# A gated attention and mixture-of-experts block: 16 units of the experts taken from the counts of three groups, beside the last group's routing

### What does this kernel compute?

```python
x = x + jnp.tanh(g_xattn[0]) * _L0_xattn_ref(_layernorm(x, axis=-1), ctx_1024, L0_xattn_Wq, ...)
x = x + jnp.tanh(g_ffn[0]) * _L0_ffn_ref(_layernorm(x, axis=-1), L0_ffn_gate_w, L0_ffn_w1, L0_ffn_w2, L0_ffn_w3)

def _L0_ffn_ref(x, gate_w, w1, w2, w3):
    ...
    logits = xf @ gate_w.T
    tw, ti = jax.lax.top_k(logits, TOPK)          # TOPK = 2 of E = 8
    tw = jax.nn.softmax(tw, axis=-1)
    cw = jnp.zeros((T, E), dtype=xf.dtype).at[jnp.arange(T)[:, None], ti].add(tw)
    out = jnp.zeros_like(xf)
    for e in range(E):
        h = jax.nn.silu(xf @ w1[e].T) * (xf @ w3[e].T)      # H = 352
        out = out + cw[:, e:e + 1] * (h @ w2[e].T)
    return out.reshape(B, S, D)
```

### What does the change do?

The expert sweep is cut in two parts. The first 16 units (EARLY) are whole units of 256 rows, found from the counts of the first three groups; their table is made on VectorE after the first 16 steps of attention. These units need no padding and no row of a later group. They begin when attention's last step is through; the last group's second choice stands before them, and its counting, its filling and its 16 row stores are spread over the steps of the first eight units. The table of the other 55 units is made in pieces after units 2 to 8, the padding is written after unit 8's loads, and SyncE waits for the table, all rows and the padding before unit 16. The expert sweep writes 16 units out as straight code, not 8. The down projection's weights are loaded after the loads of unit 1. `y_out`, `meta`, `share_of`, `y_index` and `y_sent` have eight slots, not four.

```diff
@@ -49,6 +49,10 @@
 ROW = D + 4
 TRASH = TOPK * TOKENS
 UNITS = (TOPK * TOKENS + E * (UNIT - 1)) // UNIT
+
+EARLY_GROUPS = 3
+EARLY = (EARLY_GROUPS * RG * P * TOPK - E * (UNIT - 1) + UNIT - 1) // UNIT // 8 * 8
+LATER = UNITS - EARLY
 BELOW_ALL = -3e38
 MAGIC = 0x5F3759DF
...
@@ -227,10 +232,12 @@
             def __init__(self, units, unroll, peeled):
                 self.units, self.unroll, self.peeled = units, unroll, peeled
 
-            def __call__(self, eng, lag, step):
+            def __call__(self, eng, lag, step, between=None):
                 assert lag <= self.peeled * self.unroll
                 for m in range(self.peeled * self.unroll):
                     step(m // self.unroll, m % self.unroll)
+                if between is not None:
+                    between()
                 with eng.Fori(self.peeled, self.units // self.unroll) as i:
                     for j in range(self.unroll):
                         step(i, j)
...
+        experts, combine = Sweep(UNITS, UNROLL3, 2), Sweep(GROUPS, UNROLL4, 1)
 
         past = lambda m, first: not isinstance(m, int) or m >= first
...
@@ -301,16 +310,26 @@
             attend(sp, 0, operand_step)
 
 
-            sp.wait_ge(scores_done, STEPS)
-            sp.wait_ge(av_done, STEPS)
-            sp.dma_start(w2_sb[:, :], w2).then_inc(w2_loaded, 16)
-
-            sp.wait_ge(pads_ready, 1)
-            for e in range(E):
-                row = sp.value_load(first_pad[0:1, e:e + 1], min_val=e * REGION, max_val=e * REGION + TOKENS)
-                sp.dma_start(sorted_rows[bass.ds(row, UNIT), :], pads[e * UNIT:(e + 1) * UNIT, :]).then_inc(padded, 16)
-
-            sp.wait_ge(table_ready, 1)
+            for s in range(2):
+                sp.wait_ge(op_loaded[s], STEPS // 2 * (1 + QUAD) * 16)
+            sp.wait_ge(early_ready, 1)
+            for s in range(2):
+                sp.wait_ge(scattered[s], (EARLY_GROUPS + 1 - s) // 2 * RG * TOPK * 16)
+
+            def load_weights_late():
+                sp.dma_start(w2_sb[:, :], w2).then_inc(w2_loaded, 16)
+
+            def write_pads():
+                sp.wait_ge(pads_ready, 1)
+                for e in range(E):
+                    row = sp.value_load(first_pad[0:1, e:e + 1], min_val=e * REGION, max_val=e * REGION + TOKENS)
+                    sp.dma_start(sorted_rows[bass.ds(row, UNIT), :], pads[e * UNIT:(e + 1) * UNIT, :]).then_inc(padded, 16)
+
+            def wait_for_rows():
+                sp.wait_ge(table_ready, 1)
+                for s in range(2):
+                    sp.wait_ge(scattered[s], RGROUPS // 2 * RG * TOPK * 16)
+                sp.wait_ge(padded, (E + 1) * 16)
 
             def unit_step(i, j):
                 t, s = i * UNROLL3 + j, j % 4
@@ -321,18 +340,17 @@
                     sp.wait_ge(rest_ready, t - 3)
                 sp.dma_start(w_in[s][:, :], w13[bass.ds(weight, P), :]).then_inc(w_loaded[s], 16)
 
-                if isinstance(i, int) and t == 0:
-                    for h in range(2):
-                        sp.wait_ge(scattered[h], RGROUPS // 2 * RG * TOPK * 16)
-                    sp.wait_ge(padded, (E + 1) * 16)
-
                 if experts.reached(i, j, 4):
                     sp.wait_ge(row_rest, t - 3)
                 sp.dma_start(row_in[s][:, :, :], sorted_rows[bass.ds(row, UNIT), :].rearrange("(h p) c -> p h c", p=P)).then_inc(row_loaded[s], 16)
-
-            experts(sp, 0, unit_step)
-            for s in range(4):
-                sp.wait_ge(y_sent[s], (UNITS + 3 - s) // 4 * 2 * 16)
+                if isinstance(i, int) and t == 1:
+                    load_weights_late()
+                if isinstance(i, int) and t == 8:
+                    write_pads()
+
+            experts(sp, 0, unit_step, wait_for_rows)
+            for s in range(8):
+                sp.wait_ge(y_sent[s], (UNITS + 7 - s) // 8 * 2 * 16)
 
             def y_step(i, j):
...
             pool.wait_ge(blocks_cleared, 4)
 
+            def send_rows(g, s, part, quarters=range(2)):
+
+                if quarters[0] == 0 and part == 0:
+                    pool.wait_ge(rows_ready, g + 1)
+                if quarters[0] == 0 and part % 2 == 0:
+                    pool.wait_ge(rows_copied, 2 * g + 1 + part // 2)
+                    carry_wait()
+                for q in quarters:
+                    for k in range(TOPK):
+                        pool.indirect_dma_start(sorted_rows, bass.IndirectOffsetOnAxis(ap=index[s][:, k, 2 * part + q:2 * part + q + 1], axis=0),
+                                                rows[s][:, 2 * part + q, :], None).then_inc(scattered[s], 16)
+
+            def invert_std(g, s):
+
+                pool.wait_ge(mv2_ready, g + 1)
+                pool.tensor_tensor(rstd2[s][:, :], mv2[s][:, :, 1], minus_half[:, :], ALU.pow).then_inc(rstd2_ready, 1)
+
             def attend_step(i, j):
                 m = i * UNROLL2 + j
                 g = group_of(i, j, AT_PLACE)
-                if g is not None:
-                    s = group_slot(j, AT_PLACE)
-                    pool.wait_ge(mv2_ready, g + 1)
-                    pool.tensor_tensor(rstd2[s][:, :], mv2[s][:, :, 1], minus_half[:, :], ALU.pow).then_inc(rstd2_ready, 1)
+                if g is not None and not (isinstance(g, int) and g == RGROUPS - 1):
+                    invert_std(g, group_slot(j, AT_PLACE))
+                if isinstance(m, int) and m == STEPS + 2:
+                    invert_std(RGROUPS - 1, (RGROUPS - 1) % 2)
                 if attend.live(i, j, 1):
                     n, s = m - 1, (j - 1) % 2
 
...
-                    g, s = i * (UNROLL2 // 4) + (j - AT_SEND) // 4, group_slot(j, AT_SEND)
-                    if part == 0:
-                        pool.wait_ge(rows_ready, g + 1)
-                    if part % 2 == 0:
-                        pool.wait_ge(rows_copied, 2 * g + 1 + part // 2)
-                        carry_wait()
-                    for q in range(2 * part, 2 * part + 2):
-                        for k in range(TOPK):
-                            pool.indirect_dma_start(sorted_rows, bass.IndirectOffsetOnAxis(ap=index[s][:, k, q:q + 1], axis=0),
-                                                    rows[s][:, q, :], None).then_inc(scattered[s], 16)
-
-            attend(pool, AT_SEND + 3, attend_step)
+                    send_rows(i * (UNROLL2 // 4) + (j - AT_SEND) // 4, group_slot(j, AT_SEND), part)
+
+            attend(pool, AT_SEND - 1, attend_step)
 
             def send_step(i, j):
-                if not experts.live(i, j, 4):
-                    return
-                t, s = i * UNROLL3 + j - 4, (j - 4) % 4
-                pool.wait_ge(y_ready, t + 1)
-                carry_wait()
-                for h in range(2):
-                    pool.indirect_dma_start(expert_out, bass.IndirectOffsetOnAxis(ap=y_index[s][:, h:h + 1], axis=0),
-                                            y_out[s][:, h, :], None).then_inc(y_sent[s], 16)
+                t = i * UNROLL3 + j
+                if experts.live(i, j, 4):
+                    u, s = t - 4, (j - 4) % 8
+                    pool.wait_ge(y_ready, u + 1)
+                    carry_wait()
+                    for h in range(2):
+                        pool.indirect_dma_start(expert_out, bass.IndirectOffsetOnAxis(ap=y_index[s][:, h:h + 1], axis=0),
+                                                y_out[s][:, h, :], None).then_inc(y_sent[s], 16)
+                if isinstance(i, int) and t < 8:
+                    send_rows(RGROUPS - 1, (RGROUPS - 1) % 2, t // 2, range(t % 2, t % 2 + 1))
 
             experts(pool, 4, send_step)
...
@@ -592,72 +620,133 @@
...
+            def early_table():
+
+                unit = const(C_UNIT, EARLY)
+                room = early_room[:, :].rearrange("p (k t e) -> p k t e", k=2, e=E + 1)
+                unit_f = room[:, :, :, E]
+                dve.drain()
+                whole_units(0)
+                total = add_up()
+                dve.tensor_scalar(skip[:, :], tiles_of[:, :], -float(UNIT), float(REGION), ALU.mult, ALU.add)
+                dve.tensor_scalar(begun_upto[:, 1:E + 1], total[:, :], float(EARLY), None, ALU.min)
+                dve.memset(begun_upto[:, 0:1], 0.0)
+                dve.memset(begun[:, E:E + 1], 0.0)
+                dve.drain()
+                dve.tensor_tensor(begun[:, 0:E], begun_upto[:, 1:E + 1], begun_upto[:, 0:E], ALU.subtract)
+                find_units(unit, EARLY, total, room[:, 0, :, 0:E], room[:, 1, :, 0:E], unit_f)
+                dve.drain()
+                write_units(unit, 0, EARLY, unit_f)
+                dve.tensor_copy(unit_row[:, 0:EARLY], unit_f[0:1, 1, :]).then_inc(early_ready, 1)
+
+            def later_table(t):
+
+                unit = const(C_UNIT, LATER)
+                passed = table_room[:, 0:LATER * E].rearrange("p (t e) -> p t e", e=E)
+                skipped = table_room[:, LATER * E:2 * LATER * E].rearrange("p (t e) -> p t e", e=E)
+                if t == 2:
```

(164 more changed lines are left out.)

87 lines of the change are left out of this document (40 added, 47 removed).

### What did one profiled run look like?

How to read it: one execution, slowest core, us unless ns; L and a number is a source line. 1 busy time by engine, 2 the same in 40 slices (tenths; PEclk the granted TensorE clock), 3 DMA queues, 4 the chain that set the end, 5 groups by cost and what they waited for, 6 DMA issues and landing times.

```text
span 734.0 us, 22951 instructions
## 1 busy us (share of the span) xinstructions
PE 584.4 (80%) x7453; PEld 485.0 (66%) x7454; DVE 484.5 (66%) x1563; ACT 377.5 (51%) x833; POOL 412.1 (56%) x399
## 2 busy tenths in 40 slices
PE   2988868989898897989830089999999999999500
PEld 1655636666566575656520089999999999999500
DVE  3244324788887878688763067777777777777365
ACT  2343435657574655556421056666666666666300
POOL 4566620124776748385866626666666666666500
PEclk9999978999999989899975579999999999999855
DMA  5233311111121212121134166655566665654199
GB/s 159 58 116 105 112 44 41 36 39 53 61 83 62 66 62 68 53 68 61 43 123 123 55 199 174 171 172 171 171 171 171 171 171 171 171 171 119 41 363 320
DMA packets 78250, 87.81 MB, mean 120 GB/s; under 512 B 10977, under 2 KB 62306, under 8 KB 77890
## 3 DMA queue, kind: packets, MB, share of 16 engines
q1 hardware_dynamic: 61090, 64.67, 30.0%
q0 software_dynamic: 8640, 17.97, 7.3%
q10 hardware_dynamic: 8448, 4.20, 1.9%
HBM read 56.25 MB, written 24.31 MB: 110 GB/s over the span
## 4 chain that ended last, share of the span: by engine, by line
PE 63%; DVE 12%; issue 6%; DMA 5%; POOL 5%; DVEq 4%; POOLq 3%; ACT 1%; SPq 1%; ACTq 0%
PE psum L972 21%; PE psum L982 13%; PE psum L853 6%; PE psum L875 4%; POOL sorted_rows L405 4%; DMA arena<-expert_out 4%; DVE neg_max L561 4%; PE psum L860 3%; PE psum L907 2%; PE psum L916 2%; PE psum L958 2%; DVEq L570 1%; POOLq L370 1%; PE psum L890 1%; PE psum L832 1%
## 5 line engine op out<-in xcount | busy, mean ns | idle before, releaser
L417 POOL DMA_INDIRECT expert_out<-y_out,y_index x142 | 178.3, 1256 | 97.1 <-ACT y_out L781 74.0
L405 POOL DMA_INDIRECT sorted_rows<-rows,index x128 | 125.1, 978 | 48.3 <-issue 39.4
L972 PE MATMUL psum<-xt_high,w_high 128*128 128x256 f32 (+1 forms) x426 | 126.4, 297 | 0.0
L972 PE MATMUL psum<-xt_high,w_rest 128*128 128x256 f32 (+1 forms) x426 | 120.7, 283 | 0.0
L972 PE MATMUL psum<-xt_rest,w_high 128*128 128x256 f32 (+1 forms) x426 | 119.9, 281 | 0.0
L982 PE MATMUL psum<-w_sb,hidden_t 128*128 x852 | 106.3, 275 | 0.0
L720 ACT COPY arena<-psum 128x512 f32<-128x512 f32 x128 | 69.6, 586 | 65.1 <-PE psum L853 64.8
L982 PEld LDWEIGHTS psum<-w_sb,hidden_t 128*128 128x128 f32 x852 | 100.9, 191 | 0.0
L561 DVE TENSOR_REDUCE neg_max<-psum 128x16 fp32r<-128x1024 f32 x64 | 75.3, 1218 | 28.5 <-PE psum L875 28.5
L392 POOL TENSOR_TENSOR v_blk<-v_all,const_sb 128x256 f32<-128x256 f32 x64 | 38.3, 619 | 95.7 <-PE psum L916 87.6
L658 DVE TENSOR_TENSOR w_rest<-w_in,w_high 128x704 fp32r<-128x704 f32 x71 | 63.4, 892 | 42.3 <-ACT w_high L765 41.6
(11 more groups left out here) (150 smaller groups left out, 940.8 us busy)
## 6 DMA issues: line engine op xcount, KB each, us to landing
w_in<-in_w SPq DMA_DIRECT2D x71, 352.0 KB, 3.2
row_in<-sorted_rows SPq DMA_DIRECT2D x71, 132.0 KB, 3.2
arena<-expert_out SPq DMA_DIRECT2D x16, 512.0 KB, 6.7
x_all<-in_x SPq DMA_DIRECT2D x16, 256.0 KB, 3.2
arena<-in_ctx SPq DMA_DIRECT2D x16, 256.0 KB, 2.8
q_ring<-q_all SPq DMA_DIRECT2D x32, 128.0 KB
k_mask<-k_all SPq DMA_DIRECT2D x128, 32.0 KB
out<-x_all ACTq DMA_DIRECT2D x16, 256.0 KB, 6.5
```

The costliest lines, as they stand in the source:

```text
L405: pool.indirect_dma_start(sorted_rows, bass.IndirectOffsetOnAxis(ap=index[s][:, k, q:q + 1], axis=0), rows[s][:, q, :], None).then_inc(sca ...
L417: pool.indirect_dma_start(expert_out, bass.IndirectOffsetOnAxis(ap=y_index[s][:, h:h + 1], axis=0), y_out[s][:, h, :], None).then_inc(y_se ...
L972: last = pe.matmul(bank[1 + n][0:width, k * UNIT:k * UNIT + UNIT], w_part[s][:, at:at + width], x_part[s][:, :], start=k == 0 and m == 0, ...
```

### How long did it take before?

| what | value |
|---|---|
| median of 3 runs | 735.2 us (730.64 to 739.57) |
| the profiled execution, its own time | 735.8 us |
| span of the profile | 734.0 us |
| TensorE busy | 584.4 us (80%) |
| VectorE busy | 484.5 us (66%) |
| ScalarE busy | 377.5 us (51%) |
| GpSimd busy | 412.1 us (56%) |
| mean granted clock of TensorE | 0.909 of full speed |

### What was predicted before the run?

Where the change acts, TensorE's wait for data was taken as the bound, not its matmuls. 42.5 us less 11 (VectorE) less 3.5 (attention) gives 28, say 30 with eight slots: 705 us, range 694 to 715.

### Did it help?

Change in run time: -3.3%.

The changed kernel takes 709.52 us (median of 4 runs, 707.12 to 716.0) against 735.06 us before (median of 4 runs, 730.64 to 739.57): the ratio is 0.9666, with a 95% interval of 0.9579 to 0.9753. So it is faster, by 25.5 us. The span of the profiled execution fell from 734.0 to 707.2 us.

What follows compares the result with a forecast made beforehand.

Steps and rivals of the forecast that it cites:

- The start of the experts: Between attention's last product and the experts' first: that first product starts at about 383 us, 42.5 us earlier, before give-backs.
- the early table: In the middle of attention on VectorE: the table costs some 4 us, of which about 3.5 us lengthens attention.
- The term for VectorE: In the first nine units: last group's places, fill and table for 55 units add about 11 us, nearly all on the path.
- GpSimd was said to be done by about 424 us: GpSimd's queue: the last group's 16 sends and four units' stores are done by about 424 us.
- the rows of unit 16 would still come in time: At unit 16, due near 445 us: its rows should come in time, after GpSimd's sends and stores.
- A little back from eight slots: Output slots of the expert sweep: eight slots give a little back, raising the gain from 28 to say 30 us.
- The mechanism named for a slower time: First 16 units: stores queue behind rows, slots fill, TensorE idles at half clock; 59 us lost, about 752 us; slower 0.02.

Runs made afterwards that it cites:

- second profile: The changed kernel measured again with nothing changed, on the same chip as the run with four output slots: 711.74 us, ratio 0.9640 to the kernel before.

### Why was the prediction right, and which of its steps were not?

- **Outcome.** Forecast were 705 us and a range of 694 to 715; measured were 709.5 us (ratio 0.967, 735.1 us before), a gain of 25.5 us where 30 was forecast. The main cause of the gain is the one forecast: 16 units start from rows that had long been stored, so the experts' first product comes at 387.0 us in place of 425.6 us, and the row sends and the unit table leave the path ahead of it. With the first units made to wait for the rows of all but the last group, that product came at 410.7 us and the kernel took 731.5 us, 0.991 of the time before.
- **The start of the experts** came out as sized. Forecast were 42.5 us less 3.5 us for the early table, 39 us; measured were 38.6 us. The table took 5.1 us of VectorE and lengthened the step of attention that it stands in by 4.8 us (3.4 us in a second profile); attention ended 3.7 us later (2.5 us in the second profile). Profiles of kernels with the same attention differ by up to 8 us in when it ends, so that the sum fits to 0.4 us is in part luck.
- **The term for VectorE was too large and had the wrong cause.** It said that the routing and the table between the first nine units give back 11 us, nearly all on the path. From unit 0 to unit 18, past which the pace is the old one, 11.0 us were indeed given back (10.2 us up to unit 16). That is luck, for two causes added up to it. With one GpSimd instruction (the power of the next item) moved behind four row sends, 5.0 of them came back with VectorE's work unchanged. And with about 5 us more of table work for VectorE, units 0 to 16 took 71.4 us, where the changed kernel took 71.2 us. VectorE's own share and what else is left are thus some 5 to 6 us (66.15 against 60.95 us from unit 0 to unit 16, or 5.9 us up to unit 18): 2.4 us between units 0 and 1, some 2 us around unit 7, where the largest piece of the table stands, and the rest spread out. That work of VectorE there is on the path once the stores come in time was right: with the GpSimd instruction moved, the same added work cost 5.1 us.
- **GpSimd was said to be done by about 424 us**, with the last group's sends and four units' stores, and the sum had no term for a wait for an output slot. This step failed. Its last row send started at 439.5 us and unit 3's last store at 436.9 us, and VectorE waited 0.9, 3.3 and 3.5 us for slots. Worked back from 424 us at 1.27 us each, those 24 sends and stores would start near 393.5 us, about when the sends of the group before them ended in the kernel before (its last one started at 394.8 us). But the change had put the last group's power (the instruction that inverts its standard deviations, and waits for VectorE) ahead of the sends of that earlier group. These were ready at 376.6 us and started at 383.5 us, where they had started at 373.8 us before; 3.7 us of this came from rows that were ready later. A second part is pace: GpSimd stood for 3.3 us between two sends, for a reason that the profile does not show (2.9 us in the same place before), and some sends and stores lasted up to 1.7 us where 0.96 was counted. That the rows of unit 16 would still come in time was right: SyncE waited 4.9 us for the last of them and asked for the block at 444.4 us, and no wait of TensorE for it is seen.
- **A little back from eight slots** was the wrong way to see them. In the kernel before, VectorE waited for slots for only 1.8 us in the whole sweep of the experts, so there was little to give back; what they do is let the head start through. With four, the kernel took 725.4 us (ratio 0.980 against 0.964 on the same chip), as VectorE waited 13.9 us for the store of unit 0. The mechanism named for a slower time, stores behind row sends that fill the slots, was thus real, and its size with eight slots was 5 to 7 us, not 59.
- **The total.** The forecast gain was 39 us, less 11, plus 2 for the slots, thus 30 us. Unit 0's last operand came 37.6 us earlier, 11.0 us were given back, and nothing is seen to have come from the slots: the lead was 26.65 us from unit 18 on, and the medians differ by 25.5 us.
- **Left open.** SyncE needs 10 us for the eight writes of padding, and unit 9's block is asked for only after them, at 418.6 us; the chain of waits that ended last runs through that load. TensorE waited 0.8 us for the block, and 1.6 us when the stores came in time. What GpSimd stands for between the first two sends of the last group is not known. Padding written at another place was not tried, nor was an early table spread over several steps of attention.

### What carries over to other kernels?

When work is pulled ahead of a serial tail, the engines of the tail don't become free; walk the queue of each of them, instruction by instruction, with the time at which each can start, above all those with a wait in them. One small instruction that waits, put ahead of sends that are ready, held back everything behind it and cost 5 to 7 us, 40 to 60 us later, through buffers that came free late. And before work is called "on the path", ask what else is late by as much: here 5 us of added work on VectorE cost nothing until the stores came in time, and then cost 5 us.

### What did the runs show of the hardware?

Row sends and stores are not of even length: between 396 and 406 us three GpSimd sends took 1.52, 1.56 and 1.67 us among others of 0.96 us. SyncE loaded blocks in that time, but no run shows that this is the reason. How long a store of 128 rows keeps its waiter differs too. Unit 3's second store began at 436.94 us, and VectorE went on 4.45 us later; unit 1's began at 425.56 us, and VectorE went on at 430.79 us, 5.2 us later. The 16 DMA engines were busy for 0.61 and 0.96 of the time in these stretches. With four slots unit 0's second store began at 424.73 us and VectorE went on at 426.97 us, 2.2 us later, with a DMA share of 0.17. And the last row send before the change, at 417.63 us, let the next load go with 2.31 us of DMA in the chain, with a share of 0.17. The Trainium skill gives in "DMA: Bandwidth & Descriptors", "Anatomy of one DMA — SWDGE (gpsimd) path", a fixed part of about 2.0 us a transfer from GpSimd. The 2.2 and 2.31 us lie near that; the 4.45 and 5.2 us lie well over it, in the stretches where the DMA engines were busiest.

The granted clock of TensorE fell where it had little to do: in the changed kernel it was 0.89 from 375 to 380 us, with 2.21 us busy, and 0.50, the lower of its two levels, from 380 to 390 us, the first five of which had no matmul and the last five 4.63 us of them; and it was 0.78 in the mean of the 16 us in which four slots left it busy for 4.37 us.
